# Four chained graph layers over 64 graphs: degrees of group 1 by TensorE, edge scaling as one GpSimd operation for four graphs, and all engine orders redrawn

## The chip, the cores and the metric

The kernel runs on one core of a Trainium2 chip. The metric is the device time of one execution in microseconds, as the median of several runs. A profile is taken of one execution and has its own time.

## The reference

x holds 64 graphs of 128 nodes with 256 features, adj their 128x128 weights (3% of them other than zero, and the diagonal). Four layers follow one another, and each ends in the same residual and layernorm:

```python
# L0: mean aggregation
agg = einsum('bij,bjf->bif', adj, x) / maximum(adj.sum(-1), EPS);  l0 = relu(concat([x, agg], 2) @ W.T)
# L1: two hypergraph convolutions
H = adj != 0;  w = first row of adj;  Dn = 1 / (H @ w);  Be = 1 / H.sum(1)
conv(x, W, b) = Dn * (H @ (Be * (H.T @ (x @ W.T)))) + b
l1 = conv(layer_norm(relu(conv(x, W1, b1)), gamma, beta), W2, b2) + x
# L2: mean aggregation with a bias;  L3: attention
l2 = (adj @ (x @ W + b)) / adj.sum(-1)
e = leaky_relu(Wh @ a1 + (Wh @ a2).T);  l3 = elu(softmax(where(adj > 0.5, e, -9e15), 1) @ Wh)
# after each layer
x = layernorm(x + layer(x, adj))
```

## The kernel before, in words

Work is per graph; what depends on the adjacency alone is done for a group of four graphs (GROUP = 4, 16 groups), in two buffers by turns. Each engine has a program of its own in raw form: a fill() written out by hand, a loop of one step a graph, in which step(s) handles graph s - lag in each stage, and a drain() written out by hand. Engines meet through counting semaphores (made, group_made, freed, loaded are waits; then_inc counts). The order of calls in these three functions is the order of the work; nothing reorders it at run time.

A product in fp32 is three passes on TensorE with operands split in a rounded high and a low part (split_product, L458 to L466: w_hi by hi at L462, w_lo by hi at L463, w_hi by lo at L465). For graph g TensorE runs, per step (L551), l0_project (L468; the first layer's product with x), l0_aggregate (L477 to L480), adjacency (L450 to L456; H times the scaled H, with the degrees in two more columns), conv1_aggregate (L489) and conv1_product, conv2_aggregate (L503; eight matmuls with s_l1a into bank_sh) and conv2_product, l2_aggregate (L519; with an_l1b into bank_agg) and l2_product, l3_sources (L533 to L536; spreads the attention's scores wh), l3_aggregate (L539; att_t by y) and l3_product. All of them share the matmul helper at L485.

ScalarE rounds the high parts, takes the variances (L841), the exponentials and the final norm (norm_l3, L857), writes adj_sb (keep_adj, L749) and the weights of the edges (edge_weights, L743, two columns of s_rhs; it waits for the load of at_in). VectorE makes the low parts, the residual sums (l0_residual L1338, conv1_bias L1358, beta_bias L1376, base_sum L1385, l1_residual L1395, l2_bias L1404, l2_residual L1429), the masked scores (L1459), the attention (att_inv, L1465; L1471), the means, and per group the degrees (L1238), the incidence h_t (L1274), count_edges (L1280) and edge_inverse (L1290 to L1293). In the fill it makes the constants of the later layers: gamma_columns and beta_columns (L1176, L1180, L1185), layer_columns (L1190), keep_rows (L1203 to L1207 and L1154), keep_layer_rows (L1211).

GpSimd (step at L1971) scales matrices by 1/std (scaled, L1918: s_l0, s_l1a, an_l1b), takes powers for 1/std (power, L1913), scales the scores (scale_scores, L1945, writes wh), scales the transposed adjacency by the degrees (scale_adjacency, L1955, writes an_t), scales h_t by edge_inverse into s_rhs (scale_edges, L1961) and makes xt_lo (split_xt, L1968).

SP issues all transfers (L364 to L395): the first graph, the constants, then for each group load_adj (L328 to L338), load_x (L340 to L347), turn_degrees (L349 to L356) and store (L358 to L361). turn_degrees waits for the group's inverse degrees, writes them (2 KB) to DRAM and reads them back spread over all partitions (deg_row). Group 0's degrees go another way: TensorE transposes them into a PSUM bank (first_degree_rows, L440) and VectorE multiplies (first_an, L1228 to L1231). The order of the work around the change is set by these lists: SP's, and the four functions step, fill and drain of each engine.

## Time and profile before

| | us |
|---|---|
| median of 3 runs (603.27 to 603.69) | 603.62 |
| the profiled execution, its own time | 602.01 |
| its span | 600.2 |
| around the span | 1.8 |
| TensorE (PE) busy | 568.6 |
| VectorE (DVE) busy | 556.2 |
| ScalarE (ACT) busy | 486.8 |
| GpSimd (POOL) busy | 465.0 |

The span is what the profiler saw from the first to the last instruction. Matmuls are pipelined, so the duration of one (0.28 us for 256 columns, say) overlaps the next; the distance of two starts says what one costs. "idle before <-X" is time in which an engine had nothing to run until X was done. PEclk is the granted clock of TensorE in parts of full speed. Busy shares are means over fill, loop and drain, which have different limits; the windows keep them apart.

### The profile page before, as it was taken

What the parts mean: (1) busy time and instruction counts of PE and PEld (TensorE: products, weight loads), DVE (VectorE), ACT (ScalarE), POOL (GpSimd) and SP (SyncE); (2) the same over time, 40 slices, a digit from 0 to 9 for tenths busy, and PEclk for the clock granted to TensorE, in tenths of its full rate; (3) what the DMA queues carried; (4) which work ended last, traced back from release to release, by engine and by line L of the source; (5) the groups of instructions that cost most, each with busy time, mean ns of one, the idle gap of its engine ahead of it and who ended that gap; (6) DMA issues with size and microseconds to landing.
All of it is one profiled execution on the core that took longest, in us unless ns stands there. A gap on an engine that the chain in (4) does not pass through costs nothing.

```text
span 600.2 us, 16523 instructions
## 1 busy us (share of the span) xinstructions
PE 568.6 (95%) x3924; PEld 519.1 (86%) x3924; DVE 556.2 (93%) x2320; ACT 486.8 (81%) x1563; POOL 465.0 (77%) x832
## 2 busy tenths in 40 slices
PE   4779999999999999999999999999999999999973
PEld 3568898999999999999999999999999999998962
DVE  4799989999999999999999999999999999999993
ACT  3366778888888888888888888888888888888784
POOL 3358866888888888888888888988888888888641
PEclk9799999999999999999999999999999999999995
DMA  8723031220312223120312312031221313000000
GB/s 280 247 65 98 2 89 37 73 89 7 120 37 79 83 72 89 49 81 33 122 39 73 89 72 89 3 123 37 73 88 71 90 31 95 37 3 36 2 35 36
DMA packets 18670, 43.10 MB, mean 72 GB/s; under 512 B 4112, under 2 KB 4752, under 8 KB 18576
## 3 DMA queue, kind: packets, MB, share of 16 engines
q1 hardware_dynamic: 18576, 42.05, 21.4%
q8 instruction: 34, 0.56, 0.4%
q14 instruction: 60, 0.49, 0.3%
HBM read 33.62 MB, written 8.42 MB: 70 GB/s over the span
## 4 chain that ended last, share of the span: by engine, by line
PE 83%; issue 4%; POOL 3%; SPq 3%; DMA 2%; DVE 2%; ACT 2%; POOLq 0%; DVEq 0%; ACTq 0%
PE bank_sh L485 9%; PE bank_conv L462 9%; PE bank_l L462 9%; PE bank_l L463 9%; PE bank_l L465 9%; PE bank_conv L463 9%; PE bank_conv L465 9%; PE bank_agg L485 8%; PE bank_l L485 5%; PE bank_l L480 4%; PE bank_adj L455 2%; DMA degrees_dram<-deg_inv 2%; PE bank_adj L536 1%; DMA at_in<-in_adj_cols 1%; POOL rstd_l L1913 1%
## 5 line engine op out<-in xcount | busy, mean ns | idle before, releaser
L1913 POOL TENSOR_TENSOR rstd_l<-var_eps_l,minus_half 128x1 f32<-128x1 f32 x192 | 114.0, 594 | 41.2 <-ACT squares_l L841 40.8
L841 ACT ACTIVATE squares_l<-y,shift_l 128x256 f32<-128x256 f32 x128 | 64.6, 505 | 18.1 <-DVE shift_l L1136 17.7
L462 PE MATMUL bank_l<-wl_hi,ax_hi 128*128 128x256 f32 x256 | 71.1, 301 | 1.5 <-DVE ax_lo L1419 0.9
L485 PEld LDWEIGHTS bank_sh<-s_l1a,h 128*128 128x128 f32 x512 | 66.5, 191 | 6.4 <-POOL s_l1a L1918 3.4
L485 PE MATMUL bank_sh<-s_l1a,h 128*128 128x128 f32 x512 | 67.9, 276 | 2.8 <-POOL s_l1a L1918 2.8
L1913 POOL TENSOR_TENSOR rstd_l1a<-var_eps_l1a,minus_half 128x1 f32<-128x1 f32 x64 | 39.6, 619 | 34.4 <-ACT squares_l1a L841 32.9
L463 PE MATMUL bank_l<-wl_lo,ax_hi 128*128 128x256 f32 x256 | 65.6, 280 | 0.0
L462 PE MATMUL bank_conv<-w_hi,sh_hi 128*128 128x256 f32 x256 | 63.3, 283 | 0.0
L463 PE MATMUL bank_conv<-w_lo,sh_hi 128*128 128x256 f32 x256 | 61.7, 277 | 0.0
L462 PE MATMUL bank_l<-w_hi,xt_hi 128*128 128x512 f32 x128 | 52.0, 406 | 8.5 <-DVE w_lo L1148 7.2
L793 ACT ACTIVATE sh_hi<-bank_sh 128x512 fp32r<-128x512 f32 x64 | 38.2, 597 | 25.2 <-PE bank_sh L485 24.9
L841 ACT ACTIVATE squares_l1a<-h,shift_l1a 128x512 f32<-128x512 f32 x64 | 46.3, 723 | 15.2 <-DVE shift_l1a L1136 15.0
L1961 POOL TENSOR_SCALAR s_rhs<-h_t,edge_inv 128x128 f32<-128x128 f32 x64 | 39.9, 625 | 22.7 <-DVE edge_inv L1293 22.7
L1918 POOL TENSOR_SCALAR s_l<-adj_sb,rstd_l 128x128 f32<-128x128 f32 x64 | 52.0, 812 | 5.4
L462 PE MATMUL bank_conv<-w_hi,z_hi 128*128 128x512 f32 x128 | 56.1, 439 | 0.0
L1443 DVE CUSTOM_DVE_ANT_0 junk<-y,wa_row 128x256 f32<-128x256 f32 x128 | 54.1, 422 | 0.0
L463 PE MATMUL bank_l<-w_lo,xt_hi 128*128 128x512 f32 x128 | 51.7, 404 | 0.0
L463 PE MATMUL bank_conv<-w_lo,z_hi 128*128 128x512 f32 x128 | 51.2, 400 | 0.0
L462 PEld LDWEIGHTS bank_conv<-w_hi,sh_hi 128*128 128x128 f32 x256 | 48.1, 188 | 3.3 <-DVE sh_lo L1366 0.9
L462 PEld LDWEIGHTS bank_l<-wl_hi,ax_hi 128*128 128x128 f32 x256 | 48.5, 189 | 2.7 <-DVE ax_lo L1412 1.2
L465 PE MATMUL bank_l<-wl_hi,ax_lo 128*128 128x256 f32 x256 | 50.8, 280 | 0.0
L463 PEld LDWEIGHTS bank_conv<-w_lo,sh_hi 128*128 128x128 f32 x256 | 48.1, 188 | 2.6
(140 smaller groups left out, 2113.2 us busy)
## 6 DMA issues: line engine op xcount, KB each, us to landing
out_x<-out_st SPq DMA_DIRECT2D x16, 512.0 KB, 4.9
xt_in<-in_x_feats SPq DMA_DIRECT2D x15, 512.0 KB, 3.8
x_in<-in_x_nodes SPq DMA_DIRECT2D x15, 512.0 KB, 4.7
a_in<-in_adj_rows SPq DMA_DIRECT2D x16, 256.0 KB, 2.7
at_in<-in_adj_cols SPq DMA_DIRECT2D x16, 256.0 KB, 3.2
deg_row<-degrees_dram SPq DMA_DIRECT2D x15, 256.0 KB, 4.0
w_raw<-in_w_t SPq DMA_DIRECT2D x2, 256.0 KB, 3.4
w<-in_w_t SPq DMA_DIRECT2D x1, 512.0 KB, 6.3
```

What stands on the lines that cost most here:

```text
L455: pe.matmul(bank_adj[:, 0:P + 2], h_t[:, i, j], s_rhs[:, i, j], start=True, stop=True).then_inc(adj_done, 1)
L462: pe.matmul(psum, hi[c], w_hi[:, c], start=(c == 0), stop=False)
L463: pe.matmul(psum, hi[c], w_lo[:, c], start=False, stop=False)
L465: mm = pe.matmul(psum, lo[c], w_hi[:, c], start=False, stop=(c == n - 1))
L480: pe.matmul(bank_l0[:, 0:F], an_t[:, g // GROUP % 2, g % GROUP], pb_sb[:, g % 2], start=False, stop=True, skip_group_check=True).then_inc( ...
L485: mm = pe.matmul(chunk(psum, c), chunk(stationary, c), moving, start=True, stop=True)
L793: act.activation(sh_hi[:, g % 2], bank_sh[:], ACT.Copy).then_inc(sh_rounded, 1)
L841: act.activation(squares[n][:, r], Y[n][:, r], ACT.Square, scale=WIDTH[n] ** -0.5, bias=shift[n][:, r:r + 1], accum_out=var_eps[n][:, r:r ...
L1443: dve.tensor_tensor_reduce(junk[:, r, a], y2[:, r], wa_row[:, a], 1.0, 0.0, ALU.mult, ALU.add, wh_y2[:, r, a:a + 1]).then_inc(ready, 1)
L1913: pool.tensor_tensor(rstd[n][:, r:r + 1], var_eps[n][:, r:r + 1], minus_half[:], ALU.pow).then_inc(rstd_ready[n], 1)
L1918: pool.tensor_scalar(dst, matrix, rstd[n][:, g % 2:g % 2 + 1], None, ALU.mult)\
L1961: pool.tensor_scalar(s_rhs[:, i, j, 0:P], h_t[:, i, j], edge_inv[:, i, j:j + 1], None, ALU.mult).then_inc(s_rhs_ready, 1)
```

## The change

Group 1's inverse degrees take the way of group 0's: first_degree_rows and first_an run for both groups, and turn_degrees starts with group 2, so its counts move by one group, as does scale_adjacency. scale_edges becomes one tensor_tensor of 128x512 with the inverse spread by a broadcast, and adjacency waits for the whole group. The second half of w0 and the identity are issued on ScalarE's queue ahead of its fill. beta and b2 get semaphores of their own; gamma_columns, beta_columns and keep_rows wait for what they read. The last group's store is issued in four parts, each after its graph's norm. keep_warm is defined and has no call. All orders are drawn anew; the diff shows the loops of TensorE, VectorE and GpSimd and the start of TensorE's fill. In ScalarE's, exp_att moves ahead of the variance of layer 0, and scale_x3, round_ax3, keep_adj and norm_l3 move to the end of the step; in its fill edge_weights(8) moves from ahead of variance(0, "l1a") to behind variance(1, "l1a"). VectorE's fill now runs first_an(1), beta_columns, gamma_columns, l0_residual(1), split_z(0), keep_rows, layer_columns, split_z(1), conv1_bias(0), and later keep_layer_rows, split_sh(0). In the drain conv1_aggregate(63), conv1_product(63) and conv2_product(63) stand earlier on TensorE, and on VectorE l1_residual(63) stands behind attention(60), dst_weight(61) and l2_bias(62).

```diff
+        beta_loaded = sem("beta_loaded")
+        b2_loaded = sem("b2_loaded")
...
-        def stage_from_group1(f, s, lag):
-
-            if s - lag >= GROUP:
+        def stage_from_group2(f, s, lag):
+
+            if s - lag >= 2 * GROUP:
...
-                sp.wait_ge(deg_stored, n * 16)
+                sp.wait_ge(deg_stored, (n - 1) * 16)
...
-            for c in range(KT):
-                sp.dma_start(w0_raw[:, c], w0_t[:, c]).then_inc(w0_loaded[c], 16)
-            sp.dma_start(identity[:], ident).then_inc(ident_loaded, 16)
+            sp.dma_start(w0_raw[:, 0], w0_t[:, 0]).then_inc(w0_loaded[0], 16)
             load_adj(0)
...
-            for dst, src in ((w2_rows[:], w2), (gamma_row[:], gamma.partition_broadcast(P)),
-                             (beta_row[:], beta.partition_broadcast(P)),
-                             (b2_row[:], b2.partition_broadcast(P))):
+            for dst, src in ((w2_rows[:], w2), (gamma_row[:], gamma.partition_broadcast(P))):
                 sp.dma_start(dst, src).then_inc(w2_rows_loaded, 16)
+            sp.dma_start(beta_row[:], beta.partition_broadcast(P)).then_inc(beta_loaded, 16)
+            sp.dma_start(b2_row[:], b2.partition_broadcast(P)).then_inc(b2_loaded, 16)
...
             load_x(1)
-            turn_degrees(1)
             for n in range(2, G):
                 load_adj(n)
                 load_x(n)
                 turn_degrees(n)
                 if n >= 4:
                     store(n - 4)
-            for n in range(G - 4, G):
+            for n in range(G - 4, G - 1):
                 store(n)
-            for i in range(2):
-                sp.wait_ge(stored[i], G // 2 * 16 + 16)
+            for j in range(GROUP):
+                sp.wait_ge(out_ready, GRAPHS - GROUP + j + 1)
+                sp.dma_start(out[G - 1][:, j], out_st[:, 1, j]).then_inc(stored[1], 16)
+            sp.wait_ge(stored[0], G // 2 * 16 + 16)
+            sp.wait_ge(stored[1], (G // 2 - 1 + GROUP) * 16 + 16)
...
-                pe.wait_ge(an_ready, GROUP)
+                pe.wait_ge(an_ready, 2 * GROUP)
...
-            def first_degree_rows():
-
+            def first_degree_rows(n):
 
                 pe.wait_ge(ident_loaded, 16)
-                pe.wait_ge(deg_inverted, GROUP)
+                pe.wait_ge(deg_inverted, GROUP * (n + 1))
+                psum = (bank_l3, bank_l2)[n]
                 for j in range(GROUP):
-                    mm = pe.transpose(bank_l3[:, j * P:(j + 1) * P],
-                                      deg_inv[:, 0, j:j + 1].to_broadcast([P, P]), identity[:])
+                    mm = pe.transpose(chunk(psum, j), deg_inv[:, n, j:j + 1].to_broadcast([P, P]),
+                                      identity[:])
                 mm.then_inc(degree_rows_made, 1)
+
+            def keep_warm(n):
+
+                pe.wait_ge(consts_set, CONSTS)
+                for _ in range(n):
+                    pe.matmul(bank_l2[:, 0:P], ones_col[:].to_broadcast([P, P]),
+                              ones_col[:].to_broadcast([P, P]), start=True, stop=True)
 
             def adjacency(g, ahead=-7):
                 i, j = g // GROUP % 2, g % GROUP
-                made(pe, s_rhs_ready, g)
+                group_made(pe, s_rhs_ready, g)
...
             def step(s):
+                stage(l2_aggregate, s, 6)
+                stage(l3_sources, s, 7)
+                stage(conv1_product, s, 4)
+                stage(conv2_product, s, 5)
+                stage(l2_product, s, 6)
+                stage(l0_project, s, 2)
+                stage(adjacency, s, 0)
+                stage(conv1_aggregate, s, 3)
                 stage(l3_aggregate, s, 7)
-                stage(adjacency, s, 0)
                 stage(l0_aggregate, s, 2)
                 stage(conv2_aggregate, s, 4)
                 stage(l3_product, s, 7)
-                stage(l2_aggregate, s, 5)
-                stage(l3_sources, s, 6)
-                stage(conv1_product, s, 3)
-                stage(conv2_product, s, 4)
-                stage(l2_product, s, 5)
-                stage(l0_project, s, 1)
-                stage(conv1_aggregate, s, 2)
...
             def fill():
                 l0_project(0)
-                first_degree_rows()
+                first_degree_rows(0)
                 w1_column_sums()
+                l0_aggregate(0)
                 adjacency(0)
-                l0_aggregate(0)
                 adjacency(1)
+                l0_project(1)
                 adjacency(2)
-                l0_project(1)
+                first_degree_rows(1)
+                l0_aggregate(1)
                 adjacency(3)
-                l0_aggregate(1)
                 conv1_aggregate(0)
+                w2_constant_rows()
                 l0_project(2)
                 conv1_product(0)
                 l0_aggregate(2)
+                conv1_aggregate(1)
                 adjacency(4)
-                w2_constant_rows()
-                conv1_aggregate(1)
                 adjacency(5)
                 layer_constant_rows()
                 adjacency(6)
+                conv1_product(1)
                 adjacency(7, -8)
-                conv1_product(1)
+                l0_project(3)
                 conv2_aggregate(0)
...
+            act.dma_start(w0_raw[:, 1], w0_t[:, 1]).then_inc(w0_loaded[1], 16)
+            act.dma_start(identity[:], ident).then_inc(ident_loaded, 16)
...
             def gamma_columns():
-                dve.wait_ge(w2_rows_loaded, 4 * 16)
+                dve.wait_ge(w2_rows_loaded, 2 * 16)
                 weighted_sums(w2_cols[:, 0:KT], w2_rows, gamma_row[:],
                               out_st[:, 0].rearrange("p (c t) f -> p c (t f)", c=KT)).then_inc(w2_cols_made, 1)
 
             def beta_columns():
-                dve.wait_ge(w2_rows_loaded, 4 * 16)
+                dve.wait_ge(w2_rows_loaded, 2 * 16)
+                dve.wait_ge(beta_loaded, 16)
...
-            def first_an():
-                dve.wait_ge(degree_rows_made, 1)
-                loaded(dve, at_loaded, 0)
-                dve.tensor_tensor(an_t[:, 0], at_in[:, 0], bank_l3[:].rearrange("p (g n) -> p g n", g=GROUP),
+            def first_an(n):
+                dve.wait_ge(degree_rows_made, n + 1)
+                loaded(dve, at_loaded, n * GROUP)
+                psum = (bank_l3, bank_l2)[n]
+                dve.tensor_tensor(an_t[:, n], at_in[:, n], psum[:].rearrange("p (g n) -> p g n", g=GROUP),
...
-                if g >= 3 * GROUP:
-                    dve.wait_ge(deg_stored, (g // GROUP - 2) * 16)
+                if g >= 4 * GROUP:
+                    dve.wait_ge(deg_stored, (g // GROUP - 3) * 16)
...
             def step(s):
+                stage_group(raw_degree_inverse, s, -3)
+                stage(src_weight, s, 4)
+                stage(split_z, s, 1)
                 stage(base_sum, s, 2)
-                stage(split_ax3, s, 5)
-                stage(src_weight, s, 4)
-                stage_group(masks, s, 1)
-                stage_group(degree_inverse, s, -4)
-                stage(split_z, s, 1)
+                stage(split_sh, s, 2)
+                stage(l0_residual, s, 0)
+                stage_group(edge_clamp, s, -3)
+                stage_group(degree_ratio, s, 2)
+                stage(split_ax, s, 3)
                 stage_pair(node_inverse, s, -1)
-                stage(means, s, 6, "l3")
-                stage(l0_residual, s, 0)
-                stage_group(degrees, s, -6)
-                stage(split_sh, s, 2)
-                stage_pair(node_clamp, s, -2)
-                stage_group(count_edges, s, -4)
+                stage_group(edge_inverse, s, -3)
+                stage(masked, s, 4)
                 stage(elu_sum, s, 5)
                 stage(means, s, 0, "l0")
-                stage_pair(node_rowsum, s, 0)
-                stage_group(degree_ratio, s, 1)
-                stage(split_ax, s, 3)
-                stage(masked, s, 4)
-                stage_group(edge_inverse, s, -3)
-                stage_group(edge_clamp, s, -4)
-                stage_group(raw_degree_inverse, s, 0)
                 stage(conv1_bias, s, 1)
-                stage_pair(node_scale, s, -1)
                 stage(l2_bias, s, 3)
+                stage_pair(node_clamp, s, -2)
+                stage_group(degree_inverse, s, -4)
                 stage(beta_bias, s, 1)
                 stage(att_inv, s, 4)
-                stage_group(degree_clamp, s, -6)
                 stage(means, s, 1, "l1a")
                 stage(l1_residual, s, 2)
+                stage_pair(node_scale, s, -1)
+                stage(l2_residual, s, 3)
+                stage(means, s, 2, "l1b")
+                stage_group(masks, s, -1)
                 stage(attention, s, 4)
-                stage(means, s, 2, "l1b")
+                stage_group(degree_clamp, s, -5)
+                stage(stats_of, s, 3, "l2")
+                stage_group(count_edges, s, -4)
+                stage(l3_residual, s, 5)
                 stage_group(incidence, s, -5)
-                stage(l2_residual, s, 3)
-                stage(l3_residual, s, 5)
-                stage(stats_of, s, 3, "l2")
+                stage_pair(node_rowsum, s, -1)
+                stage(moments, s, 3, "l2")
+                stage_group(degrees, s, -6)
                 stage(dst_weight, s, 3)
-                stage(moments, s, 3, "l2")
+                stage(means, s, 5, "l3")
+                stage(split_ax3, s, 4)
...
             def scale_edges(g):
-                i, j = g // GROUP % 2, g % GROUP
+                i = g // GROUP % 2
                 group_made(pool, edges_inverted, g)
-                pool.tensor_scalar(s_rhs[:, i, j, 0:P], h_t[:, i, j], edge_inv[:, i, j:j + 1], None,
-                                   ALU.mult).then_inc(s_rhs_ready, 1)
+                pool.tensor_tensor(s_rhs[:, i, :, 0:P], h_t[:, i],
+                                   edge_inv[:, i].unsqueeze(2).to_broadcast([P, GROUP, P]),
+                                   ALU.mult).then_inc(s_rhs_ready, GROUP)
...
             def step(s):
-                stage(scale_l1b, s, 6)
-                stage(power, s, 7, "l2")
                 stage(scale_scores, s, 7)
-                stage_from_group1(scale_adjacency, s, 0)
                 stage(split_xt, s, 2)
-                stage(scale_edges, s, 0)
+                stage(power, s, 9, "l3")
+                stage_group(scale_edges, s, 0)
                 stage(power, s, 3, "l0")
+                stage_from_group2(scale_adjacency, s, 0)
                 stage(scale_l0, s, 3)
-                stage(power, s, 9, "l3")
                 stage(power, s, 4, "l1a")
                 stage(scale_l1a, s, 4)
                 stage(power, s, 5, "l1b")
                 stage(add_eps, s, 6, "l2")
+                stage(scale_l1b, s, 5)
+                stage(power, s, 6, "l2")
```

## Rows read from the trace of the kernel before

**Rows 1.** The page: busy time, share of the span and instructions of each engine
```profile
PE 568.6 (95%) x3924; PEld 519.1 (86%) x3924; DVE 556.2 (93%) x2320; ACT 486.8 (81%) x1563; POOL 465.0 (77%) x832
```

**Rows 2.** Windows: stretch, length, busy us (instructions) per engine, granted clock, DMA share, GB/s
```profile
15.00:30.00 15.00, 10.69 (x42) 8.07 (x41) 11.11 (x46) 5.13 (x17) 5.71 (x9) 0.77 0.72 247
30.00:45.00 15.00, 11.29 (x68) 9.26 (x67) 14.19 (x45) 9.80 (x30) 8.18 (x13) 1.00 0.21 64
...
120.00:180.00 60.00, 60.00 (x427) 55.54 (x426) 58.39 (x253) 52.01 (x169) 50.60 (x91) 1.00 0.19 63
...
585.00:600.20 15.20, 4.92 (x21) 3.75 (x21) 4.80 (x24) 6.60 (x20) 2.94 (x6) 0.59 0.09 36
```

**Rows 3.** The chain that ended last, in the fill: start us, us, what
```profile
16.52 10.79 DMA degrees_dram<-deg_inv
...
28.22 4.15 DMA at_in<-in_adj_cols
...
32.47 0.21 ACT s_rhs L743
...
38.36 0.47 PE bank_l L465 x2
```

**Rows 4.** Timeline of the fill, VectorE and TensorE: start, us, instruction, [idle before <-releaser]
```profile
20.96 0.69 DVE L1176 CUSTOM_DVE_ANT_0 out_st<-w_rows,gamma_row 128x512 f32<-128x512 f32 x1 [2.85 <-DMA b_row<-in_b]
...
22.19 0.42 DVE L1338 SCALAR_TENSOR_TENSOR y<-bank_l,x_in 128x256 f32<-128x256 f32 x1
...
28.24 0.75 DVE L1358 SCALAR_TENSOR_TENSOR u<-bank_conv,dn,b_row 128x512 f32<-128x512 f32 x1 [0.69 <-PE bank_conv L465]
...
36.26 0.94 PE L485 MATMUL bank_sh<-s_l1a,h 128*128 128x128 f32 x6 [2.78 <-POOL s_l1a L1918]
```

**Rows 5.** The chain that ended last, three starts of conv2_aggregate in the loop
```profile
129.93 0.89 PE bank_sh L485 x8
...
138.49 0.89 PE bank_sh L485 x8
...
147.25 0.89 PE bank_sh L485 x8
```

**Rows 6.** Timeline of a group's first step, GpSimd, then TensorE
```profile
133.81 0.61 POOL L1961 TENSOR_SCALAR s_rhs<-h_t,edge_inv 128x128 f32<-128x128 f32 x1 [1.28 <-DVE edge_inv L1293]
...
140.16 0.30 POOL L1945 TENSOR_SCALAR wh<-wh_y,rstd_l 128x2 f32<-128x2 f32 x1
...
136.78 0.61 PE L485 MATMUL bank_agg<-s_l,y 128*128 128x128 f32 x4
...
140.51 0.32 PE L536 MATMUL bank_adj<-identity,wh 128*128 128x128 f32 x1
```

**Rows 7.** Groups by form, GpSimd: xcount | busy us, mean ns | idle before
```profile
L1968 POOL TENSOR_TENSOR xt_lo<-xt_in,xt_hi 128x256 fp32r<-128x256 f32 x64 | 47.4, 742 | 3.3 <-ACT xt_hi L758 3.2
...
L1961 POOL TENSOR_SCALAR s_rhs<-h_t,edge_inv 128x128 f32<-128x128 f32 x64 | 39.9, 625 | 22.7 <-DVE edge_inv L1293 22.7
...
L1955 POOL TENSOR_TENSOR an_t<-at_in,deg_row 128x128 f32<-128x128 f32 x60 | 32.2, 540 | 2.7 <-DMA deg_row<-degrees_dram 2.5
```

**Rows 8.** One tile, s_l on GpSimd, 120 to 540: duration ns min/median/max
```profile
L1918 POOL TENSOR_SCALAR s_l<-adj_sb,rstd_l x49: 607/841/1213, 126.0 to 538.4; 128x128 f32<-128x128 f32 x49
```

**Rows 9.** Timeline around the longest s_l, VectorE and GpSimd
```profile
298.00 0.48 DVE L1404 SCALAR_TENSOR_TENSOR x_b<-y,rstd_l1b,bl_row 128x256 f32<-128x256 f32 x1
...
298.07 1.21 POOL L1918 TENSOR_SCALAR s_l<-adj_sb,rstd_l 128x128 f32<-128x128 f32 x1
```

**Rows 10.** Timeline of the drain, VectorE, then SP's queue
```profile
577.83 0.48 DVE L1395 SCALAR_TENSOR_TENSOR y<-bank_conv,dn,base 128x256 f32<-128x256 f32 x1
...
597.15 0.33 SPq L361 DMA_DIRECT2D out_x<-out_st  x1
```

**Rows 11.** DMA issues: xcount, KB each, median us from issue to landing
```profile
degrees_dram<-deg_inv SPq DMA_DIRECT2D x15, 2.0 KB, 1.6
xt_in<-in_x_feats SPq DMA_DIRECT2D x1, 128.0 KB, 2.4
```

More of the change, by code:

```diff
@@ L1792, in drain @@
[L1792 to L1804 removed]
+                l3_residual(57)
+                node_rowsum(63)
+                l0_residual(62)
@@ L1822, in drain @@
                 dst_weight(60)
[L1823 to L1838 removed]
+                split_sh(63)
```

934 lines of the change are left out of this document (459 added, 475 removed).

## The prediction

> **What bounds the kernel now.** I read the engine totals first [rows 1]: TensorE (PE) is busy 568.6 of 600.2 us, VectorE 556.2, GpSimd (POOL) only 465.0. A 95% share could hide a second limit, so I split the span into stretches [rows 2]. From 120 to 180 us TensorE is busy 60.00 of 60.00 us, while VectorE holds 58.39 and GpSimd 50.60: the steady loop is TensorE's, with VectorE close behind (1.6 us free in that stretch). TensorE's idle time lies at the ends: 4.31 us between 15 and 30, 3.71 between 30 and 45, 10.28 in the last 15.2 us. In the first of these the granted clock is 0.77, in the last 0.59, so work there is also slower. What can be won is therefore in the fill, in the drain, and in any hiccup of the loop; no saved GpSimd time counts by itself.
>
> The chain of waits names the cause in the fill [rows 3]: group 1's inverse degrees go to DRAM from 16.52 on and take 10.79 us there (they wait in the transfer queue behind the constants); deg_row and group 2's adjacency are queued behind it on SP; at_in lands at 32.37; ScalarE's edge_weights(8) runs at 32.47 in front of the rounding of w2 and variance(0, l1a); and TensorE's conv2_aggregate(0) starts at 36.26 after 2.78 us of idling [rows 4].
>
> The loop has one hiccup. The starts of conv2_aggregate stand 8.56 us apart in one step and 8.76 in the next [rows 5]; the 0.20 more falls in each group's first step. There GpSimd waits 1.28 us for edge_inverse before its first scale_edges, has no idle time from there until wh (140.16 + 0.30 = 140.46), and TensorE's l3_sources starts at 140.51, just behind it [rows 6].
>
> **The change part by part.** The sum is made against the profiled execution, 602.01 us (span 600.2 and 1.8 around it); the median shown, 603.62, is 1.6 above it and I carry differences over.
>
> *Degrees of group 1 and the fill order.* Removed: two transfers, SP's wait in front of group 2's loads, four scale_adjacency on GpSimd (4 x 0.54 = 2.2 us [rows 7]). Added: four TensorE transposes and one VectorE multiplication of 128x512; no row shows that one with a PSUM operand, conv1_bias with its 0.75 us [rows 4] is the nearest of that width. With SP freed of its wait at 16.52, group 2's loads no longer land at 32.37, and edge_weights(8) moreover stands behind the first two variances of layer 1. What remains for conv2_aggregate(0) is its true chain: from conv1_bias(0) at 28.24 to 36.26 are 8.02 us, 2.78 of them idle time that edge_weights and its transfer put there [rows 4]. But conv1_bias(0) itself moves: in the new VectorE order it stands behind keep_rows, layer_columns and split_z(1), and before those behind first_an(1) and the four column sums (0.69 for the first [rows 4]). beta and b2 get semaphores of their own, so the gamma sums need not wait for the whole set, which now releases them at 20.96 after 2.85 us of idling [rows 4]. l0_residual(1), which stands at 22.19 behind the two gamma sums, then stands behind both pairs: wait shorter, queue longer, about 21.9, a gain of 0.3. keep_rows and split_z(1) are three operations of 256 columns, each near the 0.42 of l0_residual(1) [rows 4], so conv1_bias(0) comes some 1.3 us later than 28.24, 0.7 if its present wait takes part of it up, 2.3 if keep_rows waits for TensorE's constant rows: 29.0 to 30.5. Then conv2_aggregate(0) starts at 29.0 + 8.02 - 2.78 = 34.2 to 35.7, while l0_project(3), until now behind it, is done before. Taking 35 and crediting l0_project(3), three pairs of passes at 0.47 a pair [rows 3], 1.4 us, gives 36.3 + 1.4 - 35 = 2.7 us ahead. Against that stand new waits that I cannot read off, only bound: split_sh(0) is queued behind keep_layer_rows, and the projection for graph 3 moved earlier meets its buffers. I take 0.7 off: **-2.0**, bounds -5 (over half of TensorE's 8.0 idle us between 15 and 45 [rows 2]) and +1.5 (conv1_bias(0) 4.3 us later than now: the 2.78 are used up and 1.5 remains).
>
> *First load.* The second half of w0 and the identity go to ScalarE's queue; it is what the first matmul waits for, and SP's later loads go out two issues earlier. Issues in parallel save little, and behind them stand the other stalls of the same fill. Taken at 0, inside the bounds above. The waits that the change adds on SP, one before each of the last four stores, have nothing else queued behind them.
>
> *scale_edges.* Four operations of 0.625 us become one of 128x512 with two SBUF inputs. The trace has none of that width on GpSimd. The nearest rows are the same kind at 128 and 256 columns: 0.540 and 0.742 [rows 7], so 0.20 for 128 columns more; linear, 512 columns take 0.742 + 2 x 0.20 = 1.15 us. From above: four times today's 0.625, or 2.5 (no saving). I take 1.15, as the two-column slope is of the same operation. Saved: 1.35 us of GpSimd per group, 22 us in all, but off the path: GpSimd has 9 us free in 60 [rows 2]. On the path it can even cost: in the group's first step the operation grows by 1.15 - 0.61 = 0.54, scale_adjacency (0.54) moves from in front of the wait to behind the operation, and power l3 (0.6) moves in front of it. Net +0.5 on a chain that is 0.2 late. What takes it back is the 1.28 us wait: in the redrawn VectorE order the two group reductions and masked no longer stand ahead of edge_inverse. If the wait goes whole, wh comes 0.2 + 0.5 - 1.28 = 0.6 us early and the 0.20 vanishes in each of some 13 groups (52 steps over 4): -2.6. If none of it goes, wh is 0.7 late: 13 x 0.5 = +6.5. I take **-1.0**: much of the wait goes, a little comes back elsewhere. The adjacency that now needs the whole operation is covered: in TensorE's new order it stands just ahead of conv1_aggregate (136.78 [rows 6]), and 133.81 + 1.15 = 134.96, so 1.8 us of room, 0.5 even at 2.5 us.
>
> At this operation one thing speaks against the change. GpSimd's s_l operations, one form, take 607 to 1213 ns with a median of 841 [rows 8]; the longest, 1.21 at 298.07, runs beside VectorE's x_b, which reads y and bl_row from SBUF [rows 9]. A new operation of more than a microsecond, and scale_adjacency next to it, can be met by the same neighbours; doubled, 1.15 becomes 2.3, near the upper bound. The Trainium skill (GPSIMD Engine Reference, 1. Specifications) says that GpSimd shares its SBUF interfaces with VectorE, with contention where a VectorE instruction has two SBUF inputs. By that rule the sum would be that of rival A; the trace agrees, as far as that one overlap of 1.21 us goes.
>
> *TensorE's, VectorE's and ScalarE's steady orders.* TensorE's sequence is the same cycle apart from adjacency, so 8.56 us of work a step stay. VectorE's base_sum, split_ax3 and masks change places; TensorE covers them as long as each stays inside the 1.6 us in 60, a fifth of a microsecond per step. Taken at 0; if the cover is gone, 52 steps of 0.1 us make +5, inside rival A's reach.
>
> *Drain.* The last store of 512 KB is issued at 597.15 and ends at 600.2: 3.05 us [rows 10]. Split, only 128 KB remain behind the last norm. A 2 KB write took 1.6, a 128 KB load 2.4 [rows 11]; so 1.6 to 2.4, I take 2.2, **-0.8**. But the order: l1_residual(63) at 577.83 [rows 10] now stands behind attention(60), dst_weight(61) and l2_bias(62) on VectorE, and the last layer's moments behind other graphs'. Earlier conv2_product in TensorE's order does not help a chain that VectorE sets. I put the last norm 1.0 later, bounds 0 and 2.5: **+1.0**. Drain together +0.2, bounds -2 and +2.
>
> *keep_warm* is defined and never called: 0.
>
> Sum: -2.0 - 1.0 + 0.2 = -2.8. On the profile 599.2, on the median **600.8**.
>
> **Rivals.** About 0.2% (1.2 us) is what a measurement of this kernel can tell from no change.
>
> A, slower: GpSimd becomes late once a group. The new operation takes 2.3 to 2.5 us, by contention or because the broadcast brings no saving (then the part does not do what it says). Place: wh before l3_sources in each group's first step. Lateness is 0.2 + (operation - 0.61) + 0.54 - 0.6 less what comes back of the 1.28; it exceeds today's 0.2 from an operation of 1.3 us if half comes back, of 1.95 if all does. At 2.4 wh is 0.65 to 1.9 late, take 1.0: 0.8 more than today in 13 groups, +10.4; with the fill's and drain's -1.8, 603.6 + 8.6 = 612. For: rows 8 and 9. Against: rows 7, where two-input operations are no slower than the one-input ones. Chance 0.18.
>
> B, no change: the fill's gain is given back. VectorE's constant work (keep_rows, layer_columns, keep_layer_rows) now stands in front of conv1_bias(0) and split_sh(0), so that the 2.78 us won are lost in two shorter waits; the loop keeps its 0.20; the drain's -0.8 and +1.0 cancel. 603.6. For: VectorE is busy 11.11 and 14.19 of 15 us in these stretches [rows 2]. Against: the chain through the DRAM trip is undoubtedly gone. Chance 0.22.
>
> C, faster by more: the whole 2.6 us of the loop go, the fill brings 3.5 and the drain -0.5: 603.6 - 6.6 = 597. Chance 0.1.
>
> **How the numbers follow.** Forecast 0.5, its own range 599.5 to 602.3 (fill -3 to -1, loop -2 to 0); A 0.18, B 0.22, C 0.1. The range from 596.5 to 606 takes in C, the forecast, B and the mild end of A's mechanism. Faster: forecast and C, 0.6; same: B, 0.21; slower: A and a bit of B, 0.19.
>
> **What would show it.** Fill: conv2_aggregate(0) starts at 34 to 36 with l0_project(3) behind it, and no transfer of degrees in the chain before 40 us. Operation: a GpSimd row of 128x512 x16 with a mean near 1.15; 2.3 or more is rival A, then with waits of l3_sources for wh. Loop: conv2_aggregate at 8.56 in every step. Drain: last store about 2.2 us long, last norm a microsecond later relative to conv2_aggregate(59) than before. The forecast is wrong if TensorE idles between 120 and 540 us, or if the last step of the drain moves by more than 2 us.

## The result and the profile after

The changed kernel takes 602.33 us (median of 8 runs, 601.73 to 603.10) against 604.30 for the kernel before beside it (8 runs, 603.27 to 604.62): ratio 0.9971, 95% interval 0.9962 to 0.9981, so 2.0 us or 0.3% faster. The two profiled executions do not show that gain: 602.77 with a span of 600.6 after, 602.01 with 600.2 before. Why is taken up below; first, where the time went inside the profiles.

The page's first row and the windows (stretch, length, busy us of PE, PEld, DVE, ACT and POOL, granted clock, DMA share, GB/s) of the changed kernel, which answer to [rows 1, 2]:

```profile
PE 569.6 (95%) x3928; PEld 518.3 (86%) x3928; DVE 554.7 (92%) x2321; ACT 496.4 (83%) x1563; POOL 458.7 (76%) x780
```

```profile
15.00:30.00 15.00, 11.15 (x54) 8.98 (x53) 14.05 (x52) 7.86 (x22) 5.89 (x7) 0.89 0.65 243
30.00:45.00 15.00, 14.03 (x90) 11.90 (x88) 14.82 (x47) 10.44 (x31) 9.63 (x14) 1.00 0.20 72
...
120.00:180.00 60.00, 59.74 (x427) 55.31 (x426) 57.43 (x246) 52.83 (x168) 50.16 (x86) 1.00 0.21 63
180.00:240.00 60.00, 59.48 (x422) 54.68 (x421) 57.15 (x247) 52.80 (x168) 50.20 (x85) 1.00 0.22 81
...
300.00:360.00 60.00, 60.00 (x430) 55.84 (x429) 57.84 (x249) 52.98 (x172) 50.31 (x88) 1.00 0.23 79
```

TensorE gained 0.5 and 2.7 us of work in the second and third stretch of 15 us, and the granted clock of the second rose from 0.77 to 0.89. But the loop, 60.00 of 60.00 busy before, now shows 59.74 and 59.48 in most windows; 300 to 360 is whole.

TensorE's timeline, with conv2_aggregate(0), three starts of it in the loop (x8 into bank_sh), and the l3_sources (L545) of the long step, answers to [rows 4 to 6]:

```profile
7.81 0.76 PE L471 MATMUL bank_l<-w_hi,xt_hi 128*128 128x512 f32 x1 [7.81 <-DVE w_lo L1160]
...
33.59 1.16 PE L494 MATMUL bank_sh<-s_l1a,h 128*128 128x128 f32 x8
...
142.48 1.05 PE L494 MATMUL bank_sh<-s_l1a,h 128*128 128x128 f32 x8
...
151.03 1.15 PE L494 MATMUL bank_sh<-s_l1a,h 128*128 128x128 f32 x8
...
153.59 0.32 PE L545 MATMUL bank_adj<-identity,wh 128*128 128x128 f32 x1 [0.26 <-POOL wh L1960]
...
160.15 1.05 PE L494 MATMUL bank_sh<-s_l1a,h 128*128 128x128 f32 x8
```

conv2_aggregate(0) starts at 33.59 without a wait of its own, 2.67 earlier than before, and l0_project(3) now stands ahead of it, from 32.06 on, 1.5 us of work. Graph 9's starts at 107.69 (112.67 before): the fill is 4.98 us shorter. In the loop the starts are 8.55 apart, the old 8.75 of the group's first step is gone, but another step, the third, takes 160.15 - 151.03 = 9.12. l3_sources waits for wh there. Of the 11 groups between graphs 12 and 57, 9 pay it, one pays 0.1 and one nothing. From graph 11 to graph 58 the loop takes 407.29 us in place of 404.27.

GpSimd and VectorE in that step, and GpSimd's groups by form:

```profile
149.77 1.21 POOL L1933 TENSOR_SCALAR s_l1a<-adj_sb,rstd_l1a 128x128 f32<-128x128 f32 x1
...
149.82 0.41 DVE L1504 SCALAR_TENSOR_TENSOR y<-exp_h,elu_x 128x256 f32<-128x256 f32 x1
...
150.16 0.42 DVE L1289 TENSOR_SCALAR h_t<-at_in 128x512 f32<-128x512 f32 x1
```

```profile
L1933 POOL TENSOR_SCALAR s_l1a<-adj_sb,rstd_l1a 128x128 f32<-128x128 f32 x64 | 50.5, 788 | 6.0
...
L1933 POOL TENSOR_SCALAR s_l<-adj_sb,rstd_l 128x128 f32<-128x128 f32 x64 | 42.1, 657 | 0.8
...
L1976 POOL TENSOR_TENSOR s_rhs<-h_t,edge_inv 128x512 f32<-128x512 f32 x16 | 16.7, 1046 | 9.7 <-DVE edge_inv L1308 9.7
```

The new operation takes 1.05 us. It is not in the long step. There s_l1a takes 1.21, and runs while VectorE runs l3_residual (149.82) and incidence (150.16). In two of the group's other steps it takes 0.61, with only a part of l3_residual beside it, and in one 0.89, with all of it. Of all s_l1a the mean rose from 643 to 788 ns, while that of s_l fell from 812 to 657: the long encounters moved from a matrix that had slack to one that has none.

The drain, TensorE's l2_product(63), VectorE's l2_residual(63) and ScalarE's last norm:

```profile
583.43 0.35 PE L471 MATMUL bank_l<-wl_hi,ax_hi 128*128 128x256 f32 x1 [1.02 <-DVE ax_lo L1434]
...
584.58 0.48 DVE L1444 SCALAR_TENSOR_TENSOR y<-bank_l,deg_ratio,x_b 128x256 f32<-128x256 f32 x1
...
597.71 0.60 ACT L867 ACTIVATE out_st<-y,shift_std,rstd_l 128x256 f32<-128x256 f32 x1
```

The last norm ends at 598.31 and the span at 600.6, so the last store takes 2.3 us (3.1 before, 3.05 from its issue on [rows 10]). From conv2_aggregate(59) at 541.22 to the start of the last norm are 56.5 us, before 54.2 (542.36 to 596.53). Of these 2.3 us, 2.0 are there at l2_residual(63), at 584.58 (583.75 before): l2_product(63) has waited 1.02 us for split_ax3(61) on VectorE, another graph's work.

So by the profiles: -5.0 in the fill, +0.6 from graph 9 to 11 (a first long step), +3.3 from there to graph 59, +2.3 to the last norm, -0.8 for the store: +0.4 in the span.

### The profile page after: what moved, and what is told of

The parts are those of the page before. It is cut to its first block and busy times, and to the rows that moved or that the text cites. A ratio compares the mean times of both kernels' runs of the same rounds, so it can differ in the third digit from the quotient of the medians.

```text
span 600.6 us, 16497 instructions
## 1 busy us (share of the span) xinstructions
PE 569.6 (95%) x3928; PEld 518.3 (86%) x3928; DVE 554.7 (92%) x2321; ACT 496.4 (83%) x1563; POOL 458.7 (76%) x780
## 5 line engine op out<-in xcount | busy, mean ns | idle before, releaser
L1928 POOL TENSOR_TENSOR rstd_l<-var_eps_l,minus_half 128x1 f32<-128x1 f32 x192 | 123.0, 641 | 65.6 <-ACT squares_l L851 63.5
L1928 POOL TENSOR_TENSOR rstd_l1a<-var_eps_l1a,minus_half 128x1 f32<-128x1 f32 x64 | 41.8, 652 | 23.4 <-ACT squares_l1a L851 22.0
L1984 POOL TENSOR_TENSOR xt_lo<-xt_in,xt_hi 128x256 fp32r<-128x256 f32 x64 | 47.1, 736 | 14.1 <-ACT xt_hi L768 13.9
L1933 POOL TENSOR_SCALAR s_l1a<-adj_sb,rstd_l1a 128x128 f32<-128x128 f32 x64 | 50.5, 788 | 6.0
L1373 DVE SCALAR_TENSOR_TENSOR u<-bank_conv,dn,b_row 128x512 f32<-128x512 f32 x64 | 48.0, 750 | 3.6 <-PE bank_conv L474 2.8
```

The source lines that it names most:

```text
L1373: dve.scalar_tensor_tensor(out=u[:, r], in0=bank_conv1[:], scalar=dn[:, s:s + 1], in1=b1_row[:], op0=ALU.mult, op1=ALU.add)\
L1928: pool.tensor_tensor(rstd[n][:, r:r + 1], var_eps[n][:, r:r + 1], minus_half[:], ALU.pow).then_inc(rstd_ready[n], 1)
L1933: pool.tensor_scalar(dst, matrix, rstd[n][:, g % 2:g % 2 + 1], None, ALU.mult)\
L1984: pool.tensor_tensor(xt_lo[:, r], xt_in[:, g // GROUP % 2, g % GROUP], xt_hi[:, r].bitcast(F32), ALU.subtract).then_inc(xt_split, 1)
```

## The experiments

Times stand beside the kernel before on the same chip; its medians were 603.12, 602.67 and 602.76 in the three sets of runs. The changed kernel (ratio 0.9971) was not run again in these sets, so a version compares with it by the two ratios, and differences across sets below 1.6 us say little: by so much the kernel before itself differs between them (604.30 in the first).

**What makes the third step long.** Theory 1: VectorE's group operations stretch s_l1a. Theory 2: GpSimd's chain is too long because scale_adjacency or the long operation lies in it.

adj_back, GpSimd's step:

```diff
                 stage(scale_scores, s, 7)
+                stage_from_group2(scale_adjacency, s, 0)
                 stage(split_xt, s, 2)
...
                 stage(power, s, 3, "l0")
-                stage_from_group2(scale_adjacency, s, 0)
```

> The changed kernel with scale_adjacency moved back to GpSimd's place ahead of split_xt. In the changed kernel one step in four is 9.12 us long in place of 8.55, with wh late there. Theory 1 (VectorE's group operations stretch s_l1a, 1.21 us, in that step): power l1a there waits for ScalarE's variance and not for scale_adjacency, so the step stays at 9.1 and the time within 1.2 us of the changed kernel's 602.3. Theory 2 (scale_adjacency, 0.55 to 0.83 us, now lies inside the chain from power l0 to wh and makes it too long): the step goes to 8.55, 11 x 0.57 = 6 us less, 596.

608.26 us, ratio 1.0083 (1.0066 to 1.0099): both times were missed. The third step stays at 9.19; theory 2 in this form falls. The new loss is in the step after it, mostly 8.6 to 9.0, as scale_adjacency, earlier now, waits for its transfer (GpSimd's groups by form, idle time at the end of the row; 2.5 in all before [rows 7], 0.2 in the changed kernel):

```profile
L1970 POOL TENSOR_TENSOR an_t<-at_in,deg_row 128x128 f32<-128x128 f32 x56 | 29.7, 532 | 14.6 <-DMA deg_row<-degrees_dram 14.4 <-POOL an_l1b L1933 0.2
```

edges_four, back to one operation a graph:

```diff
-                stage_group(scale_edges, s, 0)
+                stage(scale_edges, s, 0)
```

> The changed kernel with scale_edges as four operations of 128x128, one a step, as before the change (adjacency waits for its own graph). Theory 1: the long operation (1.04 us) is not in the late step and its saving is idle time; four of 0.61 fit the idle time of 1.3 us in each step, so the time stays within 1 us of 602.3. Rival (the saved GpSimd time is worth something in the loop): three steps in four lose 0.3 or more each, 12 us or more, 614. Rival (the long operation itself makes the group late): faster by 3 to 6.

604.30 us, ratio 1.0019 (1.0006 to 1.0031), 2.0 us over the changed kernel by the medians and 2.9 by the ratios, so theory 1's time was missed. Its place held: the loop from graph 11 to 58 takes 407.44, as with the long operation (407.29): in the new order neither its length nor what it saves counts in the loop. Graph 9 starts at 108.91 and not at 107.69, but 0.55 of that is there at conv2_aggregate(0), at 34.14, which four other versions with the changed kernel's fill have at 32.59 to 34.11. So what the long operation brings in the fill is not shown, and where the rest of the difference lies is open.

masks_early, VectorE's step:

```diff
                 stage(means, s, 0, "l0")
+                stage_group(masks, s, -1)
+                stage_group(incidence, s, -5)
                 stage(conv1_bias, s, 1)
...
                 stage(means, s, 2, "l1b")
-                stage_group(masks, s, -1)
...
                 stage(l3_residual, s, 5)
-                stage_group(incidence, s, -5)
```

> The changed kernel with VectorE's masks and incidence (0.34 us each, once a group) moved ahead of conv1_bias, into GpSimd's idle stretch. Theory 1 (they, and the residual sum that they push along, run beside s_l1a and stretch it): s_l1a of that step falls from 1.21 to 0.65-0.8, the step to 8.55-8.65, the time by 5 to 6 us to 596-597. Theory 2 (the chain is too long by itself): s_l1a is shorter by some but conv1_bias, the variance and power l1a come 0.5 later, the step stays 9.0 or grows, 602-604.

603.33 us, ratio 0.9999 (0.9986 to 1.0013). TensorE's and GpSimd's timelines:

```profile
141.34 1.05 PE L494 MATMUL bank_sh<-s_l1a,h 128*128 128x128 f32 x8
...
149.71 0.70 PE L489 MATMUL bank_l<-pb_sb,an_t 128*128 128x256 f32 x2
150.24 1.05 PE L494 MATMUL bank_sh<-s_l1a,h 128*128 128x128 f32 x8
...
158.93 1.05 PE L494 MATMUL bank_sh<-s_l1a,h 128*128 128x128 f32 x8
...
149.35 0.68 POOL L1933 TENSOR_SCALAR s_l1a<-adj_sb,rstd_l1a 128x128 f32<-128x128 f32 x1
```

s_l1a fell from 1.21 to 0.68, and wh is no longer waited for: that VectorE's group operations stretch it is shown. But the time came back, as theory 2 had it: the step before now takes 8.90, since conv1_bias and all that ScalarE does behind it are late (l0_aggregate starts 0.70 behind l3_aggregate, 0.45 elsewhere), and this one 8.69. Loop 407.59.

loop_eased, masks_early and two moves more:

```diff
+                stage(keep_pb, s, 2)
                 stage(variance, s, 5, "l1b")
...
-                stage(keep_pb, s, 2)
...
+                stage(means, s, 1, "l1a")
                 stage(beta_bias, s, 1)
                 stage(att_inv, s, 4)
-                stage(means, s, 1, "l1a")
```

> masks_early (s_l1a of the late step 0.68 instead of 1.21 us, but pb_sb and s_l1a then 0.25 and 0.1 us late) with ScalarE's keep_pb ahead of the variance of l1b and VectorE's means of l1a ahead of beta_bias. Theory 1 (contention made the late step; what remained was order): no step over 8.7, the loop from graph 11 to 58 at 402 to 404 us in place of 407.3, the time 598 to 600. Rival (the group's 0.75 us of VectorE work has to show somewhere, as VectorE has no free time in that step): another wait of 0.4 or more a group, 602 to 603.

616.61 us, ratio 1.0235 (1.0211 to 1.0259): both expectations missed. Every step takes 8.9 to 9.1. ScalarE, in order, now waits in each step for a product that comes later than its queue needs it:

```profile
205.62 0.38 ACT L774 ACTIVATE pb_sb<-bank_l 128x256 f32<-128x256 f32 x1 [0.90 <-PE bank_l L474]
```

incidence_early, incidence alone moved ahead of conv1_bias:

```diff
                 stage(means, s, 0, "l0")
+                stage_group(incidence, s, -5)
                 stage(conv1_bias, s, 1)
...
                 stage(l3_residual, s, 5)
-                stage_group(incidence, s, -5)
```

> The changed kernel with VectorE's incidence alone (0.34 us once a group) moved ahead of conv1_bias, masks left in place. Theory 1 (contention): s_l1a in the late step falls from 1.21 to 0.8-0.95, the wait for wh from 0.26 to 0-0.1, and conv1_bias is only 0.1 to 0.2 late, so the four steps together lose 0.2 to 0.3 in place of 0.57; loop 11 to 58 at 403.5 to 405 in place of 407.3, the time 599 to 600.5. Rival (VectorE's group work shows wherever it stands, as with masks and incidence both moved): loop 407 or more, 602 to 603.

607.23 us, ratio 1.0077 (1.0055 to 1.0098): both times were missed. s_l1a of the long step fell to 0.94, so incidence had cost it 0.27, and still the four steps lose more than in the changed kernel (8.74 and 9.2). Theory 1 as a whole falls with it: the contention is real, but taking it from s_l1a is not enough. VectorE is held up as well. Its timeline, beside GpSimd's:

```profile
147.75 0.50 DVE L1323 TENSOR_SCALAR dn_max<-adj_sb 128x2 f32<-128x2 f32 x1
...
147.69 0.54 POOL L1970 TENSOR_TENSOR an_t<-at_in,deg_row 128x128 f32<-128x128 f32 x1
...
150.50 0.94 POOL L1933 TENSOR_SCALAR s_l1a<-adj_sb,rstd_l1a 128x128 f32<-128x128 f32 x1
...
152.11 0.84 POOL L1933 TENSOR_SCALAR an_l1b<-an_t,rstd_l1b 128x128 f32<-128x128 f32 x1
```

A node_clamp of two columns takes 0.50 us beside scale_adjacency (147.69). In the changed kernel it takes 0.16, but in the kernel before 0.42 in the median, so by itself it need not cost a step. What fits the four runs is that masks, incidence and degree_clamp, 0.75 us of VectorE's time, now stand in one step of the group, where neither VectorE nor GpSimd has room: ahead of conv1_bias they delay the chain to s_l1a, behind it they run beside s_l1a and an_l1b. Before the change masks stood two steps away from incidence. Putting masks back into another step was not tried, so this is an argument and not shown.

**What held the fill.** Theory: the trip of group 1's degrees. degrees_alone is the kernel before with that part alone:

```diff
-            turn_degrees(1)
...
-                first_degree_rows()
+                first_degree_rows(0)
...
+                first_degree_rows(1)
                 adjacency(3)
...
+                first_an(1)
                 gamma_columns()
...
-                scale_adjacency(4)
```

The bodies of first_degree_rows and first_an and the counts are the changed kernel's, and scale_adjacency(5 to 7) goes too.

> The kernel before with nothing but the degrees of group 1 by TensorE. Theory (the trip through DRAM alone held the fill): edge_weights(8) runs before 27 us and conv2_aggregate(0) starts at 33.5 to 34, 2.3 to 2.8 earlier than 36.26; the time falls by 2 to 3 us, since the loop behind it is unchanged. Rival (the 4.98 us that the fill gained by the loop's start came from the redrawn fill order): conv2_aggregate(0) at 35 or later, and the gain at the loop's start below 1 us.

600.60 us, ratio 0.9951 (0.9935 to 0.9967): this part alone gains 2.5 us, as its theory said, and at least as much as the whole change. The place is another matter. Its chain of waits:

```profile
31.25 0.47 PE bank_adj L454 x2
...
31.92 0.20 ACT s_rhs L743
32.12 0.94 ACT w_hi L788
...
35.51 1.16 PE bank_sh L484 x8
```

The trip has left the chain, and edge_weights(8) still runs at 31.92 (32.47 before [rows 3]): ScalarE comes to it only behind keep_adj(7), whose product TensorE makes at 31.25. In the kernel before keep_adj(7) stood right ahead of it as well:

```profile
32.05 0.28 ACT L749 ACTIVATE adj_sb<-bank_adj 128x130 f32<-128x130 f32 x1 [0.64 <-PE bank_adj L455]
```

So of two things that held edge_weights(8) the trip was the one that ended last, by some 0.2 us (an estimate: 0.42 from the start of keep_adj(7) to that of edge_weights(8) here, 0.18 in both_holds, where no transfer holds it). conv2_aggregate(0) is at 35.51 in degrees_alone; a second profile of the kernel before had it at 35.61, and store_split (below), with the fill of the kernel before, at 35.47. So in these profiles the trip was worth nothing there that is clear of their spread, and the theory falls as an account of them. The 2.5 us of the runs are more than the trace shows (below).

w2_early, the kernel before with w2's constants alone drawn forward:

```diff
                 conv1_aggregate(0)
+                w2_constant_rows()
...
+                keep_rows()
                 layer_columns()
                 conv1_bias(0)
-                keep_rows()
...
                 keep_pb(2)
+                round_w2()
...
-                round_w2()
                 variance(0, "l1a")
```

beta_columns moves ahead of gamma_columns, and beta and b2 have the changed kernel's semaphores.

> The kernel before with the constants of w2 alone drawn forward: beta and b2 with semaphores of their own, w2_constant_rows behind conv1_aggregate(0), keep_rows ahead of conv1_bias(0), round_w2 ahead of keep_adj(4); degrees and all else as before. Theory (w2's constants held the fill, its rounding of 1.05 us standing in front of variance(0, l1a)): conv2_aggregate(0) at 33.5 to 34.5, the loop's start 2 to 4 us earlier, 599.5 to 601.5. Rival (the degrees' trip): conv2_aggregate(0) stays at 35.5 or later because edge_weights(8) still waits for at_in until 32.4.

603.31 us, ratio 1.0011 (0.9994 to 1.0028). conv2_aggregate(0) at 36.27, late as the rival said, but not through edge_weights(8), which runs at 31.81. TensorE idles 4.01 us ahead of it: GpSimd now stands in scale_adjacency(4 to 7), which wait for the trip, ahead of power l1a. The chain and the windows:

```profile
31.99 2.60 POOL an_t L1959 x3
34.59 0.71 POOL rstd_l1a L1917
...
36.27 2.08 PE bank_sh L487 x8
38.35 0.43 PE bank_l L464
```

```profile
30.00:45.00 15.00, 10.58 (x52) 9.24 (x53) 10.57 (x33) 5.60 (x17) 8.60 (x12) 0.77 0.08 27
```

After that wait the granted clock is 0.77 in this stretch, and the matmuls of l0_project take 0.43 and not 0.23, as at the lower of the clock's two levels (1.2 GHz).

both_holds, the diffs of degrees_alone and w2_early together, and store_split's, below.

> The kernel before with both things that could hold the fill taken away (degrees of group 1 by TensorE, and w2's constants drawn forward), and the last store split; its loop and drain orders unchanged. Theory (two holds in parallel: each alone leaves conv2_aggregate(0) at 35.5 to 36.3 because the other still holds it): conv2_aggregate(0) at 33 to 34, the loop's start 2.5 to 4 us earlier than before, loop 404 to 405, last store 0.75 shorter: 598.5 to 600.5. Rival (the changed kernel's fill gain is in the rest of its order): conv2_aggregate(0) at 35 or later, or a loop start less than 1.5 us earlier than before.

600.27 us, ratio 0.9955 (0.9939 to 0.9970). conv2_aggregate(0) stays at 35.44, as its rival said. ScalarE's timelines, first of this kernel, then of the changed one:

```profile
32.12 0.28 ACT L754 ACTIVATE adj_sb<-bank_adj 128x130 f32<-128x130 f32 x1 [0.64 <-PE bank_adj L459]
...
32.40 0.72 ACT L846 ACTIVATE squares_l1a<-h,shift_l1a 128x512 f32<-128x512 f32 x1
```

```profile
30.71 0.28 ACT L759 ACTIVATE adj_sb<-bank_adj 128x130 f32<-128x130 f32 x1 [0.21 <-PE bank_adj L464]
30.89 0.72 ACT L851 ACTIVATE squares_l1a<-h,shift_l1a 128x512 f32<-128x512 f32 x1
...
32.34 0.28 ACT L759 ACTIVATE adj_sb<-bank_adj 128x130 f32<-128x130 f32 x1 [0.64 <-PE bank_adj L464]
```

With both gone, variance(0, l1a) still stands behind keep_adj(7) in ScalarE's list, and waits there for adjacency(7); in the changed kernel it stands ahead of it, at 30.89. So three things held the same point, each behind the other, and the redrawn list is what passes the third. That step was read, and not run by itself, and the clock counts beside it. The same fill ran once more in both_edge_inverse (below): there the granted clock from 15 to 30 was 0.89, as in the changed kernel, and not 0.77 as here, and conv2_aggregate(0) started at 34.20. That leaves some 0.6 of the 1.85 us between both_holds and the changed kernel (33.59) for the list. And this point is the smaller part of the fill's gain: both_holds has graph 9's conv2_aggregate at 111.53, only 1.1 earlier than the kernel before (0.6 than its second profile), both_edge_inverse at 111.40, the changed kernel at 107.69. The other 3.8 us come with the rest of the redrawn order, l0_project(3) ahead of conv2_aggregate(0) among it; which part brings how much was not run.

**The hiccup of the loop before, and the store.** both_edge_inverse is both_holds with one line moved, VectorE's:

```diff
+                stage_group(edge_inverse, s, -3)
                 stage(base_sum, s, 2)
...
                 stage(masked, s, 4)
-                stage_group(edge_inverse, s, -3)
```

> The same with VectorE's edge_inverse moved to the start of its step. Theory (the 0.20 us hiccup of the old loop comes from GpSimd's wait for edge_inverse in the group's first step): the step of 8.75 goes to 8.55, 13 x 0.20 = 2 to 2.6 us less than the run both_holds, 596.5 to 598. Rival (something else makes wh late there): no change against both_holds.

598.58 us, ratio 0.9930 (0.9908 to 0.9952), the fastest of all, 1.7 us under both_holds beside it and 0.6 over what was expected. The step of 8.75 is 8.55 to 8.61 in all groups, the loop 403.03 in place of 405.01. GpSimd waits 6.2 us for edge_inv in all, 22.0 without the move. This version beats both kernels.

edges_alone, the kernel before with the long operation alone (scale_edges as in the change, and in the fill one call for four):

```diff
-                stage(scale_edges, s, 0)
+                stage_group(scale_edges, s, 0)
...
-                made(pe, s_rhs_ready, g)
+                group_made(pe, s_rhs_ready, g)
```

> The kernel before with nothing but scale_edges as one operation of 128x512 once a group (1.04 us), in the old place. Theory (in the old order the operation stands in the group's first step, whose chain is already 0.20 late, and adds 1.04 - 0.61 = 0.43): the step of 8.75 goes to about 9.1, 13 x 0.35 to 0.43 = 4.5 to 5.5 us more in the loop, 607 to 608 against 602.7 to 603.1. Rival (the GpSimd time it saves in the other three steps is worth something): no change or 1 to 2 us less.

605.73 us, ratio 1.0051 (1.0034 to 1.0068). GpSimd's group and TensorE's starts:

```profile
L1961 POOL TENSOR_TENSOR s_rhs<-h_t,edge_inv 128x512 f32<-128x512 f32 x16 | 17.1, 1070 | 23.5 <-DVE edge_inv L1293 23.5
```

```profile
129.67 1.05 PE L485 MATMUL bank_sh<-s_l1a,h 128*128 128x128 f32 x8
...
138.25 1.16 PE L485 MATMUL bank_sh<-s_l1a,h 128*128 128x128 f32 x8
...
147.13 1.05 PE L485 MATMUL bank_sh<-s_l1a,h 128*128 128x128 f32 x8
```

147.13 - 138.25 = 8.88: 0.13 to 0.2 more a group, the loop 407.01. Its direction is as expected, its size half.

store_split, the kernel before with the last store in four parts:

```diff
-            for n in range(G - 4, G):
+            for n in range(G - 4, G - 1):
                 store(n)
+            for j in range(GROUP):
+                sp.wait_ge(out_ready, GRAPHS - GROUP + j + 1)
+                sp.dma_start(out[G - 1][:, j], out_st[:, 1, j]).then_inc(stored[1], 16)
```

> The kernel before with the last group's store in four parts. Theory: the last store takes 2.2 to 2.4 us instead of 3.05, the time falls by 0.7 to 0.9 us, 602.3. Rival: a store of 128 KB costs as much as one of 512 KB when it is alone, no change.

602.10 us, ratio 0.9989 (0.9974 to 1.0004): the interval holds no change and the expected gain of 0.8. In its profile the last norm ends at 596.82 and the span at 599.1, 2.3 us.

**The two profiles and the runs.** before_again is the kernel before with no edit.

> The kernel before, unchanged, for a second profile: the first one's own time, 602.01, lay 1.1 to 2.3 us under its medians. If the profile was a fast execution, the steps of this one add up to 1 to 2 us more, and it shows where (fill, the 8.75 us step, or drain).

602.04 us, span 600.2 as the first, conv2_aggregate(0) at 35.61. Nothing added up to more. The runs tell it: each lists its mean granted clock. Of the 70 runs of the kernel before in the three sets, 32 had 0.979 to 0.982, median 603.62, and 38 had 0.983 or more, median 602.35; both profiles are at 0.984. The changed kernel had 0.987 or 0.988 in all 8, degrees_alone 0.982 to 0.990. So nearly half of the kernel before's executions take 1.3 us that its profiles do not show, and go with a lower clock that the changed kernel never had.

That clock goes with the trip of the degrees. 0.981 or less stands in 24 of these 70 runs, and in 15 of the 35 runs of w2_early, edges_alone and store_split, which keep the trip. In the 74 runs of the nine versions without it (the changed kernel and the five made from it, degrees_alone, both_holds and both_edge_inverse) it stands in none. degrees_alone, which differs from the kernel before by nothing else, has it in 0 of 8 runs, the kernel before beside it in 12 of 25. So the trip did cost time, in executions that neither profile of the kernel before is one of. w2_early's profile, at 0.979, shows what can lie behind such a clock: a second stretch at half clock after a long wait in the fill. That it is this wait in the kernel before too was not seen in a profile and stays open. The lower clock accounts for at most 1.3 of the 2.7 us between the profiles (602.77 - 602.01 = +0.8) and the runs (-2.0). The kernel before's median beside the changed kernel, 604.30, also lies 1.2 to 1.6 above its medians in the later sets; why, and where the rest lies, is open.

## Why the prediction was right, and where it was not

It said 600.8, or 2.8 us faster; measured were 2.0, inside the range and beyond what a measurement can tell from none. Its terms:

*Fill, -2.0 (bounds -5 to +1.5).* Measured -5.0 at graph 9, -4.4 against the second profile: at the end of the bounds. conv2_aggregate(0) at 33.59 lies 0.6 ahead of the earliest that it gave (34.2), and l0_project(3) is done before it, as it said. The step that failed is its cause: the chain of waits [rows 3] showed the trip through DRAM, and the prediction took that for what held. The trip ended last by 0.2 us only. Three things held in turn, and degrees_alone, w2_early and both_holds show that taking away the first, the second or both leaves 35.4 to 36.3. The second error is the clock: nothing was put down for the stretch at half clock, and it became shorter (0.89 for 0.77); both_edge_inverse, with the first two things gone and that clock, has 34.2. By graph 9 taking both away is worth 0.6 to 1.1 us; 3.8 of the 5.0 come with the rest of the redrawn order. l0_residual(1) came at 22.18, forecast 21.9.

*First load, 0.* It cost 0.6: the first matmul starts at 7.81 and not at 7.21 (6.49 in the second profile). In the eight profiles with both halves on SP's queue it starts at 6.30 to 7.74, in the six with two queues at 7.63 to 7.81. In the first profiles of the two kernels the halves of w0 land 4.2 and 4.5 us after issue on two queues, 2.7 and 4.1 on one.

*scale_edges, 1.15 us.* 1.05 measured, between 1.04 and 1.13: the slope over columns held, and no contention was seen on this operation. The Trainium skill's statement on shared SBUF interfaces (GPSIMD Engine Reference, 1. Specifications), which the prediction set against the change at this place, agrees with the trace at another: s_l1a takes 0.61 with a part of l3_residual, which has two inputs in SBUF, beside it, and 0.89 with all of it. With incidence, which has one, beside it as well it takes 1.21, and 0.68 once masks and incidence are moved.

*Loop, -1.0 (bounds -2.6 to +6.5).* +3.0 (+2.4 against the second profile). The part that was argued held: the wait for edge_inverse made the hiccup (both_edge_inverse, -2.0), and it went. The step that failed is the one taken at 0, "TensorE's, VectorE's and ScalarE's steady orders", in which masks changed place: a new 0.57 appeared in another step of the group. That VectorE's group operations stretch s_l1a there is shown; that gathering them in one step is the whole cause is argued. Rival A named the price's kind, wh late once a group, and the wrong step and cause; in the old order, where it would have applied, edges_alone shows it at a fifth of a microsecond.

*Drain, +0.2.* +1.5: the store gave 0.8, as forecast, the order cost 2.3, near the bound of 2.5 and not 1.0. The place was another too: l1_residual(63), which the prediction named, is under 0.5 later by the count from conv2_aggregate(59), and l2_residual(63) 2.0.

By the profiles the sum is +0.4, so that the forecast came out is luck as far as its terms go. It came by a term that it did not have: the kernel before runs longer than its profiles show, in part at a lower clock, which left with the trip that the prediction set out to remove. Why the rest is missing from the profiles is open.

## What to carry to other kernels

The chain of waits names one holder. Before a fill is priced, list what else stands in front of the same instruction on its engine: taking one holder away shows the next. In a loop where two engines are over 90% busy, work that comes once a group should be spread over the group's steps, and a one-line move of a tiny operation (edge_inverse, 0.17 us) can be worth more than a shorter big one. A profile is one execution: before a part is written off by its trace, see whether the runs without it still have the times and clocks that the profile happened not to meet.

## What the runs showed of the hardware

GpSimd and VectorE held each other up: s_l1a took 0.61 us with a part of one VectorE operation beside it, 0.89 with all of it and 1.21 with a second one, and in incidence_early a VectorE operation of two columns took 0.50 beside GpSimd's scale_adjacency and 0.16 beside its power. A GpSimd multiplication of 128x512 with a broadcast operand takes 1.04 us where four of 128x128 take 2.44.
